# Layer 2 of a four-layer image network: the decays of one state in 16 move from SBUF to PSUM, and a Softplus block moves by one slot

**Profile.** The page is one execution under the profiler, slowest core; times in us unless marked ns, Lnnn a source line. Parts: engine busy times, 40 slices in busy tenths (PEclk is TensorE's granted clock), DMA queues, the critical chain, the costliest instruction groups (busy, mean ns, idle before and its releaser), DMA issues. The chain is left out here.

```text
span 37580.6 us, 277449 instructions
## 1 busy us (share of the span) xinstructions
PE 29584.0 (79%) x63588; PEld 12000.3 (32%) x63588; DVE 32992.7 (88%) x21843; ACT 21764.5 (58%) x42309; POOL 28494.3 (76%) x13116
## 2 busy tenths in 40 slices
PE   7787777877778777787777877778777787777877
PEld 3232332323323233232332322323223232232322
DVE  8979889798896988979889798897988979889798
ACT  5656656566565665656656565565655656556565
POOL 6949769497694976949769497694976949769497
PEclk9898988989889898898988989889898898988989
DMA  3424434243342443424434243342433424334243
GB/s 116 158 98 158 141 115 157 98 158 140 115 158 96 158 140 115 157 98 158 141 115 158 97 159 138 117 158 97 158 139 116 158 97 158 139 117 159 97 159 138
DMA packets 1387189, 5027.94 MB, mean 134 GB/s; under 512 B 164272, under 2 KB 165816, under 8 KB 1381440
## 3 DMA queue, kind: packets, MB, share of 16 engines
q1 hardware_dynamic: 1385536, 5010.20, 38.4%
HBM read 4938.25 MB, written 71.30 MB: 133 GB/s over the span
## 5 line engine op out<-in xcount | busy, mean ns | idle before, releaser
L700 PE MATMUL PS<-WORK,CST 128*128 128x512 f32 x31424 | 16936.3, 682 | 5563.8 <-POOL WORK L607 3492.3
L596 POOL TENSOR_TENSOR WORK<-WORK,XN 128x1024 f32<-128x1024 f32 x7024 | 16447.5, 2367 | 490.1 <-ACT BIG L1130 490.1
L700 PEld LDWEIGHTS PS<-WORK,CST 128*128 128x128 f32 x31424 | 6555.4, 217 | 15766.5 <-issue 10029.5
L1130 ACT ACTIVATE PS<-WORK,AN 128x512 f32<-128x512 f32 x16384 | 10652.1, 680 | 1588.4 <-DVE WORK L1702 612.9
L1695 DVE TENSOR_TENSOR_SCAN PS<-PS,HST,WORK 128x1024 f32<-128x1024 f32 x4224 | 9890.6, 2342 | 5.6 <-ACT PS L1130 5.4
L607 POOL TENSOR_TENSOR WORK<-WORK,CWIDE 128x1024 f32<-128x1024 f32 x1296 | 3052.9, 2356 | 1044.1 <-DVE WORK L1695 1044.1
L1130 ACT ACTIVATE WORK<-HST,WORK,AT 128x1 f32<-128x1 f32 x6144 | 2332.6, 380 | 2244.6 <-POOL WORK L596 2233.5
L1695 DVE TENSOR_TENSOR_SCAN WORK<-PS,HST,WORK 128x1024 f32<-128x1024 f32 x1536 | 3596.7, 2342 | 12.1 <-ACT PS L1130 12.0
L1130 ACT ACTIVATE HST<-PS 128x2 f32<-128x2 f32 x5600 | 935.8, 167 | 4462.4 <-DVE WORK L1702 3547.8
L1702 DVE TENSOR_TENSOR WORK<-PS,WORK 128x1024 f32<-128x1024 f32 x2624 | 3214.2, 1225 | 90.4
L700 PE MATMUL PS<-QLAST,CST 128*128 128x512 f32 x4672 | 2606.7, 686 | 841.0 <-POOL QLAST L607 570.2
(11 more groups left out here) (183 smaller groups left out, 33276.8 us busy)
## 6 DMA issues: line engine op xcount, KB each, us to landing
XN<-xbc_rows SPq DMA_DIRECT2D x4096, 512.0 KB, 3.8
WORK<-xbc_rows SPq DMA_DIRECT2D x2816, 512.0 KB, 4.7
CWIDE<-xbc_rows SPq DMA_DIRECT2D x2304, 512.0 KB, 3.9
BIG<-in_spec_dram SPq DMA_DIRECT2D x32, 2048.0 KB, 12.0
X<-in_x_dram SPq DMA_DIRECT2D x68, 512.0 KB, 3.7
xbc_rows<-L0S SPq DMA_DIRECT2D x512, 64.0 KB, 3.4
out_dram<-X SPq DMA_DIRECT2D x64, 512.0 KB, 4.5
xbc_rows<-WORK SPq DMA_DIRECT2D x128, 32.0 KB, 1.6
```

The lines of the kernel that those rows point to most:

```text
L596: nc.gpsimd.tensor_tensor(S.both(S.Q[u % 7]), S.both(S.DU[u // SN % 2]), S.wide(S.BW, u).unsqueeze(1).to_broadcast([P, 2, NT]), MUL).then_ ...
L700: return nc.tensor.matmul(o, w, r, start=start, stop=stop)
L1130: return nc.scalar.activation(o, i, f, **k)
```

**Old kernel.**

- time, median of 3 runs: 37586.58 us (37572.76 to 37595.86)
- time of the profiled execution: 37582.62 us, span 37580.6 us
- busy over the span: VectorE 88%, TensorE 79%, GpSimd 76%, ScalarE 58%
- scans with decays in PSUM, state to PSUM: 4224 in the largest such group, mean 2342 ns
- scans with decays in EARLY, into Q: 384 in the largest such group, mean 6115 ns
- weighing by VectorE: 1225 ns
- drive by GpSimd: 2367 ns
- weighing by GpSimd: 2356 ns
- make_du by GpSimd, one in a group: 2611 ns
- two decays of a unit: 2 x 680 ns
- seam (one column of the drives) / carry (last state of a unit) by ScalarE: 380 ns / 167 ns

**Computes.**

```python
dt = softplus(dts + dt_proj_b)
A = -exp(A_logs)
def step(h, inp):
    dt_l, u_l, B_l, C_l = inp
    dA = exp(dt_l[..., None] * A)                       # decay
    h = h * dA + (dt_l * u_l)[..., None] * B_l          # drive
    y = einsum('bkdn,bkn->bkd', h, C_l)                 # weighing and sum over the states
    return h, y
```

**Change tried.** The buffer EARLY goes. Unit n = 7 of a group is treated like all others: its decays go to its pair of PSUM banks, one unit ahead, once unit n = 5 has left them. The Softplus block moves from the turn of unit n = 6 to that of n = 5.

```diff
@@ class Scan2
-                s.EARLY = take(w)
-            def early(s, u):
-                return u % SN == 7
@@ ScalarE, decays(u)
-                    if u >= 2 and not S.early(u):
+                    if u >= 2:
                         if S.on_pool(u - 2):
                             e.wait_ge(S.scanned, u - 1)
                         else:
                             S.wait_weighed(e, u - 2)
                             if S.of(u - 2)[1] < NCH - 1:
                                 e.wait_ge(S.carried, S.carried_by(u - 2))
-                    if S.early(u) and u >= SN:
-                        e.wait_ge(S.scanned, u - SN + 1)
                     for h in range(2):
                         col = (2 * k + h) * SN + n
-                        o = S.EARLY[:, ch(h)] if S.early(u) else bank(S.banks(u)[h])
-                        act(o, S.DT[u // SN % 2][:, ch(h)], ACT.Exp,
+                        act(bank(S.banks(u)[h]), S.DT[u // SN % 2][:, ch(h)], ACT.Exp,
                             scale=AN2[:, col:col + 1]).then_inc(S.decay, 1)
@@ ScalarE, scan2()
-                    if u + 1 < S.units and not S.early(u + 1):
+                    if u + 1 < S.units:
                         decays(u + 1)
-                    if u + 2 < S.units and S.early(u + 2):
-                        decays(u + 2)
                     if n == 2 and g:
                         take_y(g - 1)
                     if g + 1 < KDIR * NCH:
-                        if n == 6:
+                        if n == 5:
                             softplus2(g + 1)
@@ VectorE, states(u)
-                    a, b, first = S.EARLY if S.early(u) else S.long(u), S.Q[u % 7], 2 * n
+                    a, b, first = S.long(u), S.Q[u % 7], 2 * n
```

**Effect.** The edit saved 3.6% of the run time.

The kernel after took 36242.76 us (median of 4 runs, 36214.73 to 36261.56), against 37586.65 us (4 runs) for the kernel before on the same chip: a ratio of 0.9642, 95% interval 0.9625 to 0.9659, 1344 us less. The profiled execution has a span of 36212.9 us, before 37580.6.

A forecast was written before the change was run, and what follows sets the result against it. VectorE was taken to bound layer 2 before, GpSimd after: 51.7 us a group instead of 54.0, at most a few tenths more, so 2.3 x 512 = 1.18 ms less. Predicted 36410 us, range 36180 to 36850.

The forecast's parts named there:

- The scan would fall from some 6 us to 2.34 us: Layer 2, one scan in 16: 5.78 us with decays in SBUF beside GpSimd, 2.34 us with decays in PSUM.
- GpSimd would become the bound, and set the group's time: Layer 2: GpSimd keeps its work, 51.7 us a group, above VectorE's floor of about 50.5 us.
- A group would take 51.7 us, so 36410 us: Layer 2: 51.7 us a group instead of 54.0, 2.3 x 512 = 1.18 ms less, 36410 us in all.
- The long scan was priced as 3.4 to 3.7 us of VectorE's time a group, with VectorE as the bound: VectorE, the bound before: the shorter scan takes about 3.4 us a group from it, nearer 3.7 by its mean.
- The Softplus block would cost VectorE 0.6 us a group, and be hidden: Ahead of unit 7's decays: some 0.6 us a group, fitting into VectorE's 1.2 us of slack under GpSimd.
- The strongest way to a slower kernel: Block, seam, carry and decays, 5.7 us, all delay VectorE: 55.6 us a group, 38400 us; chance of slower 0.06.

**Why the prediction was right, and where it was off.**

**The main cause.** In the kernel before, one scan in 16 read both inputs, decays and drives, from SBUF. It stood still while GpSimd worked: 5.8 us in the group read closely and 6.3 us at the median, where the others take 2.34, and with GpSimd made to wait until that scan was done the same instruction took 2343 ns at the median. GpSimd in turn had the weighing of that scan's states next in its list and waited for the scan. Over the span it stood idle 1340.2 us before its weighings, behind VectorE's scans; with all decays in PSUM it is 106.7 us. Those 1233.5 us are most of the measured 1344. The Trainium skill states the rule (SBUF — State Buffer, section "Who interferes with whom"): a VectorE instruction with two SBUF inputs contends with a GpSimd instruction that reads SBUF, and one with at most one SBUF input does not, outside the two-port modes. The traces agree on both halves: 6.3 us at the median beside GpSimd against 2343 ns without it with both inputs in SBUF, and at most 2353 ns for the same scans with their decays in PSUM, beside a GpSimd busy for all of the stretch read. (The starting state, one value for each partition, comes from SBUF in both.)

**The scan would fall from some 6 us to 2.34 us.** Right, on 512 scans. It was read from one place in the trace, where the scan ended 2.14 us after the third GpSimd product, and the runs bore that reading out: in the kernel before with a wait that left GpSimd one product beside the scan, the scan ended 2.14 us after that one, and with the wait one turn earlier, so that none was left, it took 2343 ns.

**GpSimd would become the bound, and set the group's time.** Right. It is busy for 1310.00 of 1310 us in a stretch of layer 2, and one more GpSimd product of 2.6 us a group made the kernel after 1314 us slower, where the product itself is 1332.6 us. One more VectorE product of 1.23 us a group cost 238 of its 627 us.

**A group would take 51.7 us, so 36410 us.** This term was off by a little: a group takes 51.3 us and the kernel 36243 us, 167 us less than predicted and inside the range of 36180 to 36850. The term took GpSimd's busy share of a stretch of the kernel before (1252.62 of 1310) for what GpSimd needs in a group. Some 35 us of the 167 are rounding: the share gives 2.37 us less a group, 1213 us over 512 groups, where 2.3 us were counted. That idle time of GpSimd was sized well, as 1233.5 us of it went. What the share missed is that the busy time of before was itself too long: 29 of the 8192 drives stood still behind the SBUF scan in their turn and took over 4.3 us instead of 2.35, some 58 us together, and with GpSimd held off that scan the drives were busy for 55 us less. What else went, some 50 us or 0.1 us a group, was not found.

**The long scan was priced as 3.4 to 3.7 us of VectorE's time a group, with VectorE as the bound.** That was half the picture. With GpSimd kept away from the scan, VectorE was relieved of nearly 4 us a group, and the kernel gained only 149 us, because the hold left GpSimd waiting for scans about as long as before (1302.6 us against 1340.2). The two engines were tied to each other at this unit: VectorE could not scan while GpSimd worked, and GpSimd could not weigh until the scan was done. The prediction's sum was still nearly right, since it took the new time from GpSimd's work and not from the 3.7 us.

**The Softplus block would cost VectorE 0.6 us a group, and be hidden.** Right in size: 0.68 us in the timeline after, and hidden there, as GpSimd, the bound, has no idle time in that stretch. Over the span VectorE waited for decays 810.8 us at its scans, 442 more than before, 0.86 us a group. The slot is worth something only together with the rest: moved alone in the kernel before, it changed nothing (ratio 0.9999, 0.999 to 1.0009); left in its old place with all decays in PSUM, it made VectorE's wait 1.64 us and the kernel 36487 us, 244 more than the whole change, with GpSimd idle for 205 us more. What the prediction did not name is that path to GpSimd: in the old place the block also stands ahead of the copy of unit 7's last state by ScalarE, which GpSimd's weighing of unit 7 waits for; the weighing began 0.13 us after that copy ended, having waited 0.77 us.

**The strongest way to a slower kernel**, in which all 5.7 us of the block, the seam, the carry and the decays behind it stand in VectorE's way, did not come about even in the old slot, where the wait was 1.64 us.

**What to carry to other kernels.**

Before a buffer is moved from PSUM to SBUF to get ahead of a late engine, look at how many SBUF inputs the VectorE instruction that reads it then has, and whether GpSimd is at work beside it: here that made 2.3 us into 6.3 at the median. When two engines hold each other up, the gain of a repair is the idle time of the one that becomes the bound (2.4 us of GpSimd a group, of 2.6 gained), not the excess on the one that looks long (3.4 to 4 us), and that idle time is in the waits of the trace before anything is built. A block of work that is to be hidden belongs where the engines that will wait for it have most to do first: of the two slots tried here, the better one has two turns of scan and weighing on VectorE ahead of the wait, and no unit that GpSimd weighs right behind the block.

**What the runs showed of the hardware that was not expected.**

A scan with two SBUF inputs did not get its turn between two GpSimd products that follow each other. In the kernel before, at 1486.59 us, it began during the second of three and ended 2.14 us after the third; in the run where GpSimd was held off one product too late it began 0.14 us ahead of the record of a GpSimd product, as the one before that was ending, and still ended 2.14 us after it. Its length follows where in a product it began: in the kernel before, the 27 scans that began within 0.1 us of a product's start took 6.75 to 6.82 us, and 170 that began 1.0 to 1.1 us after one took 5.75 to 5.84. The Trainium skill (SBUF — State Buffer, section "SBUF: two separate sides") says that whichever of the two instructions starts first has the shared pair of ports for the whole instruction and the other fully blocks. The traces agree that one blocks fully, and show that a stream of GpSimd products can keep the scan out for more than the one it met.

It also goes the other way, with those 29 drives of over 4.3 us. One of them in the kernel before (timeline, VectorE and GpSimd):

```profile
1646.09 6.66 POOL L596 TENSOR_TENSOR WORK<-WORK,XN 128x1024 f32<-128x1024 f32 x2
1646.47 4.12 DVE L1695 TENSOR_TENSOR_SCAN QLAST<-WORK,QLAST 128x1024 f32<-128x1024 f32 x1
```

Two products take 6.66 us there instead of the 4.67 or so that two take elsewhere, and the scan only 4.12: it got in between them, and the second product was the one that stood still. What decides it was not tried.
